# A fused vision and text model on one core: order of the state-space loop's vector work, and result buffers of the first expert

**Trace summary.** How to read it: one execution, slowest core, us unless ns; L and a number is a source line. 1 busy time by engine, 2 the same in 40 slices (tenths; PEclk the granted TensorE clock), 3 DMA queues, 4 the chain that set the end, 5 groups by cost and what they waited for, 6 DMA issues and landing times.

```text
span 1421.3 us, 28279 instructions
## 1 busy us (share of the span) xinstructions
PE 1354.3 (95%) x9946; PEld 1329.2 (94%) x9946; DVE 801.6 (56%) x2016; ACT 696.9 (49%) x1539; POOL 431.4 (30%) x406
## 2 busy tenths in 40 slices
PE   8999998999978899879999999999999999999997
PEld 8989998899977889879999999999999999999997
DVE  5578887788866787625435435435435435435432
ACT  4654555888855555424434434434435434434432
POOL 1466774211100676761111111111112111111111
PEclk9999999999988889989999999999999999999999
DMA  7970002000000232442212213202213202210100
GB/s 261 246 150 0 0 0 107 14 0 0 1 17 28 71 87 72 131 100 99 60 39 79 69 37 88 66 20 80 59 31 89 68 15 81 66 21 7 11 9 10
DMA packets 89391, 84.91 MB, mean 60 GB/s; under 512 B 39876, under 2 KB 80256, under 8 KB 89072
## 3 DMA queue, kind: packets, MB, share of 16 engines
q1 hardware_dynamic: 44496, 70.08, 16.2%
q0 software_dynamic: 44544, 13.22, 6.4%
q10 hardware_dynamic: 288, 0.79, 0.2%
HBM read 56.84 MB, written 32.56 MB: 63 GB/s over the span
## 4 chain that ended last, share of the span: by engine, by line
PE 56%; POOL 1%; DVE 1%; issue 1%; DMA 1%; ACT 0%; POOLq 0%; ACTq 0%; DVEq 0%
PE S L560 7%; PE S L561 7%; PE S L562 7%; PE O L914 6%; PE O L916 6%; PE O L915 6%; PE R L560 6%; PE R L562 5%; PE R L561 5%; POOL xrows L1698 1%; PE X L845 1%; DMA out_h<-ys,tix 1%; POOLq L91 0%; PE X L793 0%; DVE gxlo L1549 0%
## 5 line engine op out<-in xcount | busy, mean ns | idle before, releaser
L1722 POOL DMA_INDIRECT out_h<-ys,tix x72 | 151.9, 2110 | 644.6 <-ACT ys L1161 401.1
L1601 DVE TENSOR_TENSOR hm<-gl,S 128x374 f32<-128x374 f32 (+1 forms) x144 | 78.3, 544 | 328.6 <-ACT gl L1171 328.6
L914 PE MATMUL O<-wohi,mhi 128*124 128x256 f32 (+3 forms) x792 | 225.9, 285 | 6.5 <-ACT ys L1161 6.5
L916 PE MATMUL O<-wohi,mlo 128*124 128x256 f32 (+3 forms) x792 | 223.6, 282 | 0.0
L915 PE MATMUL O<-wolo,mhi 128*124 128x256 f32 (+3 forms) x792 | 223.5, 282 | 0.0
L560 PE MATMUL S<-gxhi,whi 128*128 128x374 f32 (+3 forms) x576 | 192.9, 335 | 7.6 <-DVE gxlo L1549 5.8
L561 PE MATMUL S<-gxlo,whi 128*128 128x374 f32 (+3 forms) x576 | 192.5, 334 | 0.0
L562 PE MATMUL S<-gxhi,wlo 128*128 128x374 f32 (+3 forms) x576 | 192.4, 334 | 0.0
L560 PE MATMUL R<-gxhi,whi 128*128 128x374 f32 (+1 forms) x480 | 160.1, 333 | 0.0
L562 PE MATMUL R<-gxhi,wlo 128*128 128x374 f32 (+1 forms) x480 | 159.9, 333 | 0.0
L561 PE MATMUL R<-gxlo,whi 128*128 128x374 f32 (+1 forms) x480 | 159.7, 333 | 0.0
(11 more groups left out here) (259 smaller groups left out, 3352.6 us busy)
## 6 DMA issues: line engine op xcount, KB each, us to landing
wst<-in_w SPq DMA_DIRECT2D x16, 1368.0 KB, 9.3
wost<-in_wo SPq DMA_DIRECT2D x8, 1280.0 KB
xrows<-wst SPq DMA_DIRECT2D x1, 9275.0 KB, 53.4
pst<-in_patches SPq DMA_DIRECT2D x7, 864.0 KB, 6.6
out_h<-h SPq DMA_DIRECT2D x16, 276.0 KB
gr<-xrows SPq DMA_DIRECT2D x16, 258.8 KB
gr<-xrows SPq DMA_DIRECT2D x24, 128.4 KB
gr<-xrows SPq DMA_DIRECT2D x8, 256.7 KB
```

Of the source, the lines that this page charges most:

```text
L914: nc.tensor.matmul(o, lh, wohi[0:hn, i, :], start=i == 0, stop=False)
L916: ins = nc.tensor.matmul(o, ll, wohi[0:hn, i, :], start=False, stop=i == NH - 1)
L1601: nc.vector.tensor_tensor(hm[i % 2][0:hn, 0:n], gl[i % 2][0:hn, 0:n], banks((S, R)[i % 2], n, hn)[:, 1, :], ALU.mult).then_inc(s["hm_done" ...
L1722: pool.indirect_dma_start(out=out, out_offset=bass.IndirectOffsetOnAxis(tix[j][0:a, t:t + 1], 0), in_=ys[t][0:a, :], in_offset=None, bound ...
```

**Starting point.**

- median of 3 runs: 1422.22 us (1418.34 to 1423.09)
- profiled execution: its time, its span: 1423.13 us, 1421.3 us
- mean granted clock of TensorE, profiled execution: 0.974
- TensorE busy: 1354.3 us, 95%
- VectorE busy: 801.6 us, 56%
- ScalarE busy: 696.9 us, 49%
- GpSimd busy: 431.4 us, 30%

**Computes.**

```python
# state-space layer, on the layer-normed h
x_proj = jnp.einsum('bld,nd->bln', x, B_w)
h_t = A * h_{t-1} + x_proj[:, t]          # scan over the tokens
y = jnp.einsum('lbn,dn->bld', hs, C_w) + x * D_param
h = h + y
# mixture of experts, on the layer-normed h: 8 groups, 8 experts, top 2, capacity 140
logits = jnp.einsum('GSM,ME->GSE', x, router_w)
dispatch, combine = _gating_top2(logits, C)
expert_inputs = jnp.einsum('GSEC,GSM->EGCM', dispatch, x)
hidden = jax.nn.gelu(expert_inputs @ w0) * (expert_inputs @ w1)
h = h + jnp.einsum('EGCM,GSEC->GSM', hidden @ wo, combine)
```

**Modification.** In `ssm`, VectorE now subtracts the low part of the next chunk (`ln_lo`) ahead of `add_out` and `rows_stats`, and the router's `place` and `choose` come ahead of both, `place` right behind the counts. ScalarE's `exp_logits` moves up accordingly. The statistics of the last two chunks come one chunk later. The splits of the up-weights, and ScalarE's wait for their load, start at chunk 5 (`FILLED`) instead of chunk 2. The streaming matmuls into `S` run in every chunk instead of from chunk 5 on. The first expert's second block gets result buffers of its own, `ys_first`, so that its writes wait for no add; its third block waits for the adds of both earlier blocks.

```diff
--- before.py
+++ after.py
@@ -233,7 +233,9 @@
         wolo = sbuf(ctx, "wolo", [P, NH, D], F32R)
         gap1 = sbuf(ctx, "gap1", [P, 800])
         wlo_late = [sbuf(ctx, f"wlo{i}", [P, 2 * KD, HT[i][1]], F32R) for i in range(WL_EARLY, NH)]
-        gap2 = sbuf(ctx, "gap2", [P, 5096])
+        gap2 = sbuf(ctx, "gap2", [P, 1840])
+        ys_first = [sbuf(ctx, f"yf{i}", [SMAX, D]) for i in range(ST)]
+        gap4 = sbuf(ctx, "gap4", [P, 5096 - 1840 - ST * D])
         whi = sbuf(ctx, "whi", [P, 2 * KD, H], F32R)
         wlo = [sbuf(ctx, f"wlo{i}", [P, 2 * KD, HT[i][1]], F32R) for i in range(WL_EARLY)] + wlo_late
         gr, gate, tix, gxhi, gxlo = ([None] * NJ for _ in range(5))
@@ -827,9 +829,8 @@
                     logits(c - 3, 1 - u)
                 if live(c, 2):
                     router_transpose(c - 2, R, STEADY_R if c >= FILLED else 0)
-                if c >= FILLED:
-                    pe.wait_ge(s["s_scan"], c + 1)
-                    keep_streaming(S, STEADY_S)
+                pe.wait_ge(s["s_scan"], c + 1)
+                keep_streaming(S, STEADY_S)
 
             pipeline(ssm, NCH)
 
@@ -1091,20 +1092,21 @@
                     take_xf(c - 3, 1 - u)
                 if c:
                     state_hi(c, u)
+                if u == 1 and c >= ROUTE - 1:
+                    exp_logits((c - ROUTE + 1) // 2)
                 if live(c, -2):
                     state_norm_act(act, n + 2, c + 2)
                 if c and live(c, -1):
                     act.wait_ge(s["so_ps"], c)
                     ln_hi(act, n + 1, 1 - u)
-                if u == 1 and c >= ROUTE - 1:
-                    exp_logits((c - ROUTE + 1) // 2)
                 if live(c, 2):
                     norm_rows(c - 2)
-                if c == 2:
+                if c == FILLED:
+                    act.wait_ge(s["w_load"], 32)
+                if c == 3:
                     state_rstd(1, slice((NCH - 2) * TPC, NTILE))
-                    act.wait_ge(s["w_load"], 32)
-                if 2 <= c < 2 + NH:
-                    split_w(0, c - 2)
+                if FILLED <= c < FILLED + NH:
+                    split_w(0, c - FILLED)
 
             pipeline(ssm, NCH)
 
@@ -1156,9 +1158,12 @@
                         act.wait_ge(s["y_ps"], q * ST + t + 2)
                         act.wait_ge(s["meta"], q + 1)
 
-                        if not (fixed(q) and q == 0):
+                        if first:
+                            if j == 2:
+                                act.wait_ge(added[t], 32)
+                        else:
                             act.wait_ge(added[t], q * 16)
-                        nc.scalar.activation(ys[t][0:a, :], O[0:a, (t % 2) * 512:(t % 2) * 512 + D], ACT.Copy,
+                        nc.scalar.activation((ys_first if first and j == 1 else ys)[t][0:a, :], O[0:a, (t % 2) * 512:(t % 2) * 512 + D], ACT.Copy,
                                              scale=gate[j][0:a, t:t + 1]).then_inc(s["y_sb"], 1)
 
                     if j == 0 and not first:
@@ -1504,25 +1509,22 @@
                     state_lo(c, u)
                 if u == 0 and c >= ROUTE:
                     take_counts((c - ROUTE) // 2)
-                if c == ROUTE:
-                    place(0)
+                    place((c - ROUTE) // 2)
+                if u == 1 and ROUTE - 1 <= c < NCH - 1:
+                    choose((c - ROUTE + 1) // 2)
+                if c and live(c, -1):
+                    ln_lo(dve, n + 1, 1 - u)
                 if live(c, 1):
                     add_out(c - 1)
                     rows_stats(c - 1)
-                if c and live(c, -1):
-                    ln_lo(dve, n + 1, 1 - u)
-                if c < 2:
-                    state_stats(NCH - 2 + c)
-                    state_moments(NCH - 2 + c)
-                    state_keep(NCH - 2 + c)
-                if c == 3:
+                if c in (1, 2):
+                    state_stats(NCH - 3 + c)
+                    state_moments(NCH - 3 + c)
+                    state_keep(NCH - 3 + c)
+                if c == 4:
                     state_nb(1, slice((NCH - 2) * TPC, NTILE))
-                if u == 1 and ROUTE - 1 <= c < NCH - 1:
-                    choose((c - ROUTE + 1) // 2)
-                if u == 0 and c > ROUTE:
-                    place((c - ROUTE) // 2)
-                if 2 <= c < 2 + WL_EARLY:
-                    split_w(0, c - 2)
+                if FILLED <= c < FILLED + WL_EARLY:
+                    split_w(0, c - FILLED)
 
             pipeline(ssm, NCH)
 
@@ -1536,7 +1538,7 @@
 
                 if not (fixed(e) and e == 0):
                     for t in range(ST):
-                        dve.wait_ge(added[t], (e * NJ + j - NJ + 1) * 16)
+                        dve.wait_ge(added[t], 32 if fixed(e) and e == 1 and j == 0 else (e * NJ + j - NJ + 1) * 16)
                 a, last = slot_tiles(CHUNKS[j][1])[0][1], slot_tiles(CHUNKS[j][1])[2][1]
                 for n, ts in ((a, slice(0, 2)), (last, slice(2, 3))):
                     nc.vector.tensor_copy(tix[j][0:n, ts], gr[j][0:n, ts, D])
@@ -1720,7 +1722,7 @@
                                 pool.wait_ge(added[before_], e * (NJ * 16))
                         stand_alone(pool)
                         pool.indirect_dma_start(out=out, out_offset=bass.IndirectOffsetOnAxis(tix[j][0:a, t:t + 1], 0),
-                                                in_=ys[t][0:a, :], in_offset=None, bounds_check=NTOK - 1,
+                                                in_=(ys_first if first and j == 1 else ys)[t][0:a, :], in_offset=None, bounds_check=NTOK - 1,
                                                 oob_is_err=False, compute_op=ALU.add).then_inc(added[t], 16)
 
             expert(0, True)
```

**Forecast.** TensorE was taken to set the pace in the state-space loop and first expert. Buffers -6.5, low part -4, streaming +3, clock -6 make -13.5 us; with 1 us off for GpSimd, 1410 us, range 1399 to 1419.

**Outcome.** Faster: a run takes 0.91% less time than it did.

| | before | after |
|---|---|---|
| median time | 1422.65 us | 1411.37 us |
| lowest to highest | 1418.19 to 1427.97 us | 1406.80 to 1415.63 us |
| ratio, 95% interval | | 0.9909 (0.9886 to 0.9933) |
| span of the profiled execution | 1421.3 us | 1410.5 us |
| mean granted clock of TensorE, profiled execution | 0.974 | 0.980 |

The kernel is faster by 0.91%. Where the time went is read from the starts of the same instructions in both traces: the scans of the chunks on VectorE, and the low parts `gxlo` of the first expert's three blocks. Each figure is the difference of two such starts, and the last one runs to the end of the span.

What follows compares the result with a forecast made beforehand.

Steps and rivals of the forecast that it cites:

- The sum: Loop and first expert together: -6.5 - 4 + 3 - 6 = -13.5 us, 1 us taken off for GpSimd, so 1410 us.
- The buffers: First expert, second block: new result buffers remove TensorE's 6.5 us wait; 1 us off for GpSimd's scatters.
- The low part: State-space loop: the low part ahead of the add removes about 4 of TensorE's 5.0 us waiting on `xlo`.
- The waits for `rows`: State-space loop: TensorE's waits for `rows`, 9.2 us in ten pieces, stay, as that path is not shortened.
- Streaming and clock: State-space loop: five added streaming groups add 3 us; a quarter of 24 us lost to clock returns, 6 us.
- The splits: State-space loop: weight splits that move to later chunks are off the path that sets the pace; no time counted.
- The other side: Streaming costs 8 us without better clock, third block's wait gives back 6.5 us: 1426 us; slower had chance 0.04.

**Why the prediction held, and which terms of it were off.**

**The sum.** The forecast was 1410 us, and the kernel takes 1411.37 us, 0.91% less than before. The main cause has two parts that add. The first expert's second block gets result buffers of its own: alone on the kernel before they gave 0.39% (0.9961, 0.9948 to 0.9975), some 5.5 us. VectorE's new order in the loop, the router's steps and the low part ahead of the add and the statistics: the loop's changes without the buffers gave 0.49% (0.9951, 0.9935 to 0.9968), some 7 us, and with either half of the order undone the kernel was back at the time of before. The forecast had 5.5 us for the buffers (6.5 less 1) and 7 us for the loop (4 for the low part and 6 for the clock, less 3 for the streaming). That the loop's sum came out is in part luck: its gain hung on a second move that the forecast did not price, and the 4.6 us given back in chunks 9 to 15 and the longer waits for `rows` were not foreseen either.

**The buffers.** The forecast took 6.5 us for them, TensorE's wait for a result buffer, and 1 us off for the third block's rows. In the traces the stretch between the second and the third block's low parts fell from 46.58 to 39.54 us, 7.0 us. The mechanism is the one named: the first block's adds are queued behind GpSimd's scatters, which ended at 619.5 us before and at 615.8 us after, and ScalarE no longer waits for these adds. The giving-back is there as well, 2.2 us instead of 1, because the third block's rows come from the same scatters: their load was issued at 617.4 us, behind the last of them. What the forecast left out is the clock: before, the block's restart ran at 0.50 from 630 to 636 us; after, the clock is at 0.50 from 630 to 632 us and at 1.00 from 634 us. The waits alone (6.5 less 2.2) make 4.3 of the 7.0 us; the rest, about 2.7 us, is put down to that clock as an estimate. These two errors have opposite signs, so the term came out near its size in part by luck. The third block's wait for the adds of both earlier blocks costs nothing in the trace: its three result copies waited for matmuls alone. On that wait for both adds together, the Trainium skill, "DMA: Bandwidth & Descriptors", section "Why a DMA increments its semaphore by 16 and not by 1", says that two DMAs in flight on one semaphore can satisfy the first one's count between them before the first has landed; no run here shows it.

**The low part.** The forecast counted 4 us for TensorE's wait on the low part, as a gain of that move alone. The wait did fall by 4.2 us (5.0 to 0.8), but the step is wrong in that the gain does not come from that move alone. With the low part ahead and the router's `choose` and `place` put back behind, the kernel took 1421.13 us, and TensorE waited for the copied logits at each count, 1.3 us a time. With the router's steps ahead and the low part put back, it took 1424.44 us and waited 13.6 us for the low part in the loop. Chunks 5 to 9, where VectorE's work is the same in all of these kernels, took 40.8 us before, 34.6 with both moves, and 41.4 and 40.7 with the router's steps or the low part put back: there either move alone gained nothing. The forecast did not name the router's steps at all, though the trace of before shows what they held up. TensorE's end of the state matmuls, and VectorE, in the kernel before (start us, us):

```profile
451.79 0.29 PE L562 MATMUL S<-xhi,blo 128*128 128x276 f32 x1
```

```profile
447.59 0.95 DVE L1465 TENSOR_TENSOR h<-h,O 92x768 f32<-92x768 f32 x1 [2.69 <-PE O L767]
...
453.79 0.20 DVE L1424 TENSOR_TENSOR m<-r 92x48 bf16<-92x48 f32 x1
454.03 0.69 DVE L1460 TENSOR_TENSOR wlo<-wst,whi 128x512 fp32r<-128x512 f32 x1
454.64 0.72 DVE L1352 TENSOR_TENSOR_SCAN hs<-at,S 128x276 f32<-128x276 f32 x1
```

The scan's input was there at 452.1 us, and the scan ran at 454.64 us, behind the last step of `choose` and a split. After the change the same scan:

```profile
449.29 0.29 PE L564 MATMUL S<-xhi,blo 128*128 128x276 f32 x1
```

```profile
450.44 0.65 DVE L1465 TENSOR_TENSOR wlo<-wst,whi 128x512 fp32r<-128x512 f32 x1
451.02 0.72 DVE L1357 TENSOR_TENSOR_SCAN hs<-at,S 128x276 f32<-128x276 f32 x1
```

The input ended at 449.6 us and the scan started 1.4 us later, not 2.5. The steps of `choose` now run from 443.97 to 447.2 us, where VectorE had stood 2.69 us for TensorE's output ahead of the add. The Trainium skill, "PSUM — Partial Sum Buffer", section "Engine vs sequencer instructions", says that VectorE's queue is a strict FIFO; the trace agrees, the scan stood 2.5 us behind work that it did not need.

**The waits for `rows`.** The forecast let them stay at 9.2 us. They rose to 13.7 us: one of 4.8 us in chunk 2, and two of 2.1 and 2.2 us at 500 and 520 us. The add and the statistics that the normed rows need now come later on VectorE, behind the low part, and ScalarE's wait for the statistics rose from 6.7 us in 5 pieces to 40.2 us in 15. In chunk 1 VectorE stood 2.30 us for ScalarE's `xhi` ahead of the low part, and the add began 4.6 us after the scan; with the low part alone put back it began after 3.3 us, the waits for `rows` summed to 7.3 us, none over 2.2 us, and chunks 0 to 5 took 36.9 us instead of 39.5, in one execution each. So in the first chunks, where no router's step is due, the low part ahead has a price that the forecast did not count. The two later waits are not in the traces of two kernels that keep the whole order (the splits from chunk 2 again, or no early streaming), so the order alone does not make them.

**Streaming and clock.** The forecast added 3 us for the early streaming and took 6 us off for a better clock. In chunks 0 to 4 the streaming neither earns nor costs anything that can be told from the spread: without it the kernel took 1406.0 us, ratio to before 0.9896 (0.9867 to 0.9925), which overlaps the interval of the whole change. The clock did rise where the waits went, from 0.84 to 0.90 in chunks 5 to 9. There TensorE's waits fell from 5.1 to 2.2 us, and its busy time from 35.6 to 32.4 us for nearly the same matmuls (303 and 307 in the records), so about half of the 6.2 us is clock, about 3 us against the forecast's 6. In chunks 9 to 15, 4.6 us were given back in the profiled execution, which the forecast did not see.

**The splits** were put down as off the path. They are no part of the gain: with the splits from chunk 2 again the kernel took 1405.2 us, ratio to before 0.9886 (0.9866 to 0.9906). Whether moving them costs stays open, as that interval overlaps the one of the whole change.

**The other side.** The forecast's way to a slower kernel was a third block that gives back 6.5 us waiting for its rows. It gave back 2.2 us.

**What to carry to other kernels.**

On an engine that works in program order, put bookkeeping where that engine waits for another, not ahead of the operation the others wait for; list each operation's input time against its start to find what is held up. Two moves on one engine need not add: here taking either one away lost the gain of both, and only runs with each half undone showed it. A wait taken away uncovers the next one in the same chain, so price the next resource (here the scattered rows, 2.2 us) together with the first.

**What the runs showed of the hardware.**

The granted clock fell behind short waits. After the change TensorE waited 2.12 us at 500 us and 2.19 us at 520 us, and the matmuls right behind ran at the lower level:

```profile
500.61 1.18 PE L785 MATMUL R<-idt,rows 92*128 92x92 f32 x6 [2.12 <-ACT rows L1083]
501.51 1.63 PE L775 MATMUL S<-chi,bhi 128*128 128x256 f32 x6
502.94 0.43 PE L562 MATMUL S<-xhi,bhi 128*128 128x276 f32 x1
```

Six streaming matmuls took 1.63 us there, 0.96 us at full clock in the kernel before, and the granted clock from 498 to 508 us was 0.66. A value between 0.50 (1.2 GHz) and 1.00 (2.4 GHz) is a mean over time at both levels. The same instructions can run at two paces. The kernel without early streaming is the same from chunk 5 on, and its waits for `rows` in chunks 10 to 15 are 0.5 us each instead of 2.1 and 2.2 us; the two stretches take 42.61 and 49.22 us. The scans keep the same distances up to chunk 10 (34.63 and 34.66 us from chunk 5 to 9, then 8.77 us in both) and part there, with VectorE's count; after the change and without early streaming:

```profile
489.28 0.16 DVE L1436 TENSOR_SCALAR cnt<-S 92x8 f32<-92x8 f32 x1 [1.98 <-PE S L809]
```

```profile
482.87 0.16 DVE L1437 TENSOR_SCALAR cnt<-S 92x8 f32<-92x8 f32 x1 [0.43 <-PE S L809]
```

In the slower trace TensorE had just run at the lower level (the six transposes into `X` took 1.07 us at 485.15 us, 0.64 us at 479.17 us in the faster one), the counts came late, and what now stands behind them on VectorE (`place`, the low part, the add, the statistics) came late with them: the next scan followed after 9.85 us, 8.50 us in the faster one, and then came the wait of 2.12 us for `rows`. That the late counts brought on this wait is read from the traces, not tested. The kernel without early streaming spread from 1401.4 to 1415.8 us, so one profiled execution does not tell which pace is the usual one, and what starts it stays open.

The load of the third block's rows was issued at 617.4 to 618.2 us, and TensorE could go on with them at 627.1 us. In between, the DMA engines were full (DMA share 1.03 to 1.15 from 622 to 628 us). GpSimd's queue of adds (`q0`) and the queue of the loads (`q1`) both took part; queue, packets, MB and share of 16 engines from 622 to 628 us:

```profile
q1 hardware_dynamic: 1177, 1.19, 61.8%
q0 software_dynamic: 1019, 0.38, 47.6%
```

Most of the loads' bytes were not these rows (385 KB): SyncE had issued the next expert's down-weights `wost`, 1368 KB, from 618.6 us on, right behind them. Which of the two, the adds or the weights, held the rows was not separated.
